# Layer norms of finished batches moved into the producing stage, and wide attention scores formed from each head's own 64 rows

### Which function is being tuned?

```python
def _layernorm(x, axis=-1, eps=1e-05):
    m = jnp.mean(x, axis=axis, keepdims=True)
    v = jnp.var(x, axis=axis, keepdims=True)
    return (x - m) / jnp.sqrt(v + eps)

x = x + L0_attn(_layernorm(x))          # one head
x = x + L0_xattn(ctx, _layernorm(x))    # 16 heads of 8, 154 context keys
x = x + L0_ffn(_layernorm(x))           # 8 experts, routed
x = x + L1_attn(_layernorm(x))          # 16 heads of 8
x = x + L1_xattn(_layernorm(x), ctx)
x = x + L1_ffn(_layernorm(x))           # one gated network
x = x + L2_attn(_layernorm(x))          # state space scan; ends in a layer norm of its own, * gamma + beta
x = x + L2_xattn(_layernorm(x), ctx)
x = x + L2_ffn(_layernorm(x))           # 8 experts; adds its normed input too
x = x + L3_attn(_layernorm(x))
x = x + L3_xattn(_layernorm(x), ctx)    # "wide": 16 heads of 64
x = x + L3_ffn(_layernorm(x))           # 8 experts

# L3_xattn
Q = einsum('bsd,hdk->bhsk', queries, WQ) + bQ;  K = einsum('btd,hdk->bhtk', keys, WK) + bK
scores = einsum('bhsk,bhtk->bhst', Q, K) / sqrt(64)
attn = softmax(where(causal_ok & pad_ok, scores, -1e6))
```

### What was edited?

All blocks share one set of norm tiles (`net.n`), and `net.normed` says how many batches of them the block before has left finished. The cross attention computes the norms of batches 0 and 1 in six pieces between its row maxima, and that of batch 2 in its tail; the narrow attention computes those of batches 0 to 2 in its tail; the scan block does so for the norm that ends the scan. The next block norms only batch 3 (`early` = 3), and TensorE may transpose the other batches at once. This holds for the blocks after the three cross attentions (three expert routers), after the two narrow attentions (the cross attention of layer 1 and the block ahead of the wide attention), and for the end of the scan. The blocks after expert stages norm all four, as before. In the router block the transposes have four PSUM banks in place of two, ScalarE writes the rounded copy `x_hi` that VectorE wrote, and the end of the scan adds beta on GpSimd.

In the wide attention each head's scores come from a matmul over its own 64 rows and 154 keys, heads j = 0, 2 in one bank and j = 1, 3 in the other; the masks of both banks follow behind all four matmuls.

```diff
-def vector_layernorm(dve, ch, xin, xn, n, done=None):
-    for t in range(n.tiles):
+def vector_layernorm(dve, ch, xin, xn, n, done=None, first=0):
+    lo = first * QT
+    for t in range(lo, n.tiles):
         last = dve.bn_stats(n.stats[:, t, :], xin[:, t, :])
...
+PIECES = 6
+def vector_norm_piece(dve, ch, xin, n, lo, hi, i):
+    at = slice(lo, hi)
+    if i == 0:
+        for t in range(lo, hi):
+            last = dve.bn_stats(n.stats[:, t, :], xin[:, t, :])
+        ch.link(last)
+    elif i == 1:
+        for t in range(lo, hi):
+            last = dve.bn_aggr(n.aggr[:, t, :], n.stats[:, t, :])
+        ch.link(last)
+    elif i == 2:
...
+    elif i < PIECES - 1:
+        for _ in range(2 if i == 3 else 1):
+            ch.link(dve.tensor_tensor(n.sq[:, at], n.rstd[:, at], n.rstd[:, at], ALU.mult))
...
+    else:
+        for t in range(lo, hi):
+            last = dve.tensor_scalar(n.xn[:, t, :], xin[:, t, :], n.aggr[:, t, 0:1], n.rstd[:, t:t + 1], ALU.subtract, ALU.mult)
+        ch.link(last)
@@ narrow_block, vector, tail @@
+            dve.wait_ge(sem("x_added"), B - 1)
+            ahead_tiles = (B - 1) * QT
             for n in range(done, LAST):
+                for i in (0, 1) if n < LAST - 1 else (2, 3, 4, 5):
+                    vector_norm_piece(dve, ch, net.x, net.n, 0, ahead_tiles, i)
                 normalise(n)
...
+    net.normed = B - 1
@@ cross_block, vector @@
-            vector_layernorm_of(dve, ch, net.x, k.n, 0, QT).then_inc(sem("xn_ready"), 1)
+            if not early:
+                vector_layernorm_of(dve, ch, net.x, k.n, 0, QT).then_inc(sem("xn_ready"), 1)
...
-            vector_layernorm_of(dve, ch, net.x, k.n, QT, B * QT).then_inc(sem("xn_ready"), 1)
+            vector_layernorm_of(dve, ch, net.x, k.n, max(early, 1) * QT, B * QT).then_inc(sem("xn_ready"), 1)
...
                 maximum(c)
+                if n % GROUPS == 0 and n >= 2 * GROUPS and i < PIECES:
+                    e = n // GROUPS - 2
+                    if i == 0:
+                        dve.wait_ge(sem("x_added"), e + 1)
+                        dve.wait_ge(sem("xT_done"), B)
+                    vector_norm_piece(dve, ch, net.x, k.n, e * QT, (e + 1) * QT, i)
...
+            dve.wait_ge(sem("x_added"), B - 1)
             for n in range(done, LAST):
                 normalise(n)
+                for i in range(2):
+                    vector_norm_piece(dve, ch, net.x, k.n, (B - 2) * QT, (B - 1) * QT, 2 * (n - done) + i)
...
+    net.normed = B - 1
@@ Wide and wide_block @@
-        self.kk = sb("kk", [P, HEADS, KPAD])
+        self.kk = sb("kk", [P, HEADS // 2, KPAD])
...
-                dve.scalar_tensor_tensor(k.kk[:, 2 * c:2 * c + 2, 0:S2], over(ps[2 + c % 2][:, 0:S2], 1, 2), w("x3_bk")[:, c:c + 1],
-                                         over(w("halfsel"), 2, S2), ALU.add, ALU.mult).then_inc(sem("kk_ready"), 1)
+                dve.tensor_scalar(k.kk[:, c, 0:S2], ps[2 + c % 2][:, 0:S2], w("x3_bk")[:, c:c + 1], None, ALU.add).then_inc(sem("kk_ready"), 1)
...
-                    last = dve.reduce_max(k.m[:, n % 2, 2 * i:2 * i + 2], ps[2 * (n % 2) + i][:, 0:2 * S2].rearrange("p (h k) -> p h k", h=2), AX)
+                    last = dve.reduce_max(k.m[:, n % 2, i::2], ps[2 * (n % 2) + i][:, 0:2 * S2].rearrange("p (h k) -> p h k", h=2), AX)
...
+                for j in range(GROUP):
+                    c, rows = 2 * g + j // 2, slice(XHD * (j % 2), XHD * (j % 2 + 1))
+                    out = ps[2 * (n % 2) + j % 2][:, j // 2 * S2:(j // 2 + 1) * S2]
+                    pe.matmul(out, k.qT[rows, c, t * P:(t + 1) * P], k.kk[rows, c, 0:S2], start=j < 2, stop=False, skip_group_check=True)
                 for i in range(2):
-                    c = 2 * g + i
                     out = ps[2 * (n % 2) + i][:, 0:2 * S2].rearrange("p (h k) -> p h k", h=2)
-                    pe.matmul(out, k.qT[:, c, t * P:(t + 1) * P], k.kk[:, 2 * c:2 * c + 2, 0:S2], start=True, stop=False)
-                    pe.matmul(out, w("negi"), over(k.mq[:, t, 0:S2], 1, 2), start=False, stop=True).then_inc(sem("scores_done"), 1)
+                    pe.matmul(out, w("negi"), over(k.mq[:, t, 0:S2], 1, 2), start=False, stop=True, skip_group_check=True).then_inc(sem("scores_done"), 1)
@@ router_block @@
+    x_banks = ps[4:8]
...
-            vector_layernorm(dve, ch, net.x, n.xn, n, sem("xn_ready"))
+            vector_layernorm(dve, ch, net.x, n.xn, n, sem("xn_ready"), early)
...
-                    ch.link(dve.tensor_copy(parts.x_hi[:, at], net.xnT_all[:, at]))
-                    ch.link(dve.tensor_tensor(parts.x_lo[:, at], net.xnT_all[:, at], parts.x_hi[:, at].bitcast(F32), ALU.subtract))
+                    dve.wait_ge(sem("x_high"), b + 1)
+                    ch.link(dve.tensor_tensor(parts.x_lo[:, at], x_banks[b][:], parts.x_hi[:, at].bitcast(F32), ALU.subtract))
...
-                nc.scalar.copy(net.xnT_all[:, b * S:(b + 1) * S], ps[6 + b % 2][:]).then_inc(sem("xnT_ready"), 1)
+                nc.scalar.copy(net.xnT_all[:, at], x_banks[b][:]).then_inc(sem("xnT_ready"), 1)
+                if parts:
+                    nc.scalar.copy(parts.x_hi[:, at], x_banks[b][:]).then_inc(sem("x_high"), 1)
...
-                pe.wait_ge(sem("xn_ready"), b + 1)
-                if b >= 2:
-                    pe.wait_ge(sem("xnT_ready"), b - 1)
+                if b >= early:
+                    pe.wait_ge(sem("xn_ready"), b - early + 1)
...
+    net.normed = 0
@@ scan_block, vector, tail @@
+            dve.wait_ge(sem("r_ready"), B - 1)
+            for i in range(3):
+                vector_norm_piece(dve, ch, k.n.xn, k.n, 0, (B - 1) * QT, i)
             apply_gate(B - 1)
+            for i in range(3, PIECES):
+                vector_norm_piece(dve, ch, k.n.xn, k.n, 0, (B - 1) * QT, i)
             residual(B - 1)
@@ scan_finish @@
+        @block.gpsimd
+        def _(pool):
+            pool.tensor_tensor(net.x[:], net.x[:], over(w("m_beta"), 1, B * QT), ALU.add).then_inc(sem("beta_added"), 1)
...
-            ch.link(vector_layernorm(dve, ch, xn, xn, k.n))
+            ch.link(vector_layernorm(dve, ch, xn, xn, k.n, first=B - 1))
             ch.link(dve.tensor_tensor(xn[:], xn[:], over(w("m_gamma"), 1, B * QT), ALU.mult))
-            ch.link(dve.tensor_tensor(xn[:], xn[:], over(w("m_beta"), 1, B * QT), ALU.add))
+            dve.wait_ge(sem("beta_added"), 1)
             ch.link(dve.tensor_tensor(net.x[:], net.x[:], xn[:], ALU.add))
```

More of the change, by code:

```diff
@@ L276, in __init__ @@
         self.coef = self.sb("coef", [P, QT, B, E8])
+        self.n = Norm(self, self.sb, B * QT)
+        self.normed = 0
         self.banks = ctx.enter_context(nc.psum_tensor("banks", [P, 8, 512], F32))
@@ L330, in end_of_block @@
     net.nc.all_engine_barrier()
-def vector_layernorm(dve, ch, xin, xn, n, done=None):
-    for t in range(n.tiles):
+def vector_layernorm(dve, ch, xin, xn, n, done=None, first=0):
+    lo = first * QT
+    at = slice(lo, n.tiles)
+    for t in range(lo, n.tiles):
         last = dve.bn_stats(n.stats[:, t, :], xin[:, t, :])
     ch.link(last)
-    for t in range(n.tiles):
+    for t in range(lo, n.tiles):
         last = dve.bn_aggr(n.aggr[:, t, :], n.stats[:, t, :])
     ch.link(last)
[L347 to L350, removed]
+    ch.link(dve.tensor_scalar(n.var[:, at], n.aggr[:, at, 1], EPS, None, ALU.add))
+    dve.tensor_scalar(n.vh[:, at], n.var[:, at], -0.5, None, ALU.mult)
+    ch.link(dve.tensor_scalar(n.bits[:, at], n.var[:, at].bitcast(I32), 1, None, ALU.logical_shift_right))
+    ch.link(dve.tensor_scalar(n.rstd[:, at].bitcast(I32), n.bits[:, at], -1.0, float(0x5F3759DF), ALU.mult, ALU.add))
     for _ in range(3):
[L352 to L355, removed]
+        ch.link(dve.tensor_tensor(n.sq[:, at], n.rstd[:, at], n.rstd[:, at], ALU.mult))
+        ch.link(dve.tensor_tensor(n.sq[:, at], n.sq[:, at], n.vh[:, at], ALU.mult))
+        ch.link(dve.scalar_tensor_tensor(n.rstd[:, at], n.sq[:, at], 1.5, n.rstd[:, at], ALU.add, ALU.mult))
+    for t in range(lo, n.tiles):
         last = dve.tensor_scalar(xn[:, t, :], xin[:, t, :], n.aggr[:, t, 0:1], n.rstd[:, t:t + 1], ALU.subtract, ALU.mult)
@@ L648, in narrow_project @@
     nc, sem, ps, w = net.nc, net.sem, net.ps, net.w
-    n = Norm(net, sb, B * QT)
+    n = net.n
     full = sb("full", [P, 2, 2, S])
@@ L955, in _ @@
                         done = n - 1
+            dve.wait_ge(sem("x_added"), B - 1)
+            ahead_tiles = (B - 1) * QT
             for n in range(done, LAST):
+                for i in (0, 1) if n < LAST - 1 else (2, 3, 4, 5):
+                    vector_norm_piece(dve, ch, net.x, net.n, 0, ahead_tiles, i)
                 normalise(n)
+            assert LAST - done == 2
             add_output(B - 1)
@@ L1223, in __init__ @@
         self.kind, self.masked = kind, kind in ("row", "add")
-        self.n = Norm(net, sb, B * QT)
+        self.n = net.n
         self.qs = sb("qs", [P, 1])
@@ L1258, in cross_block @@
     nch, nun = CCHUNKS, CUNITS
```

(42 more changed lines are left out.)

### What does the profiler show before the change?

The page is one execution under the profiler, slowest core; times in us unless marked ns, Lnnn a source line. Parts: engine busy times, 40 slices in busy tenths (PEclk is TensorE's granted clock), DMA queues, the critical chain, the costliest instruction groups (busy, mean ns, idle before and its releaser), DMA issues. The chain is left out here.

```text
span 2623.2 us, 35892 instructions
## 1 busy us (share of the span) xinstructions
PE 2103.5 (80%) x11968; PEld 1397.2 (53%) x11992; DVE 1653.1 (63%) x4036; ACT 1028.7 (39%) x2290; POOL 542.7 (21%) x907
## 2 busy tenths in 40 slices
PE   7696999976998796557774995696699878988788
PEld 3354788853555455222332553585343346866677
DVE  5565677764674565569996455456688565555655
ACT  2353222211564452255551343321177633443333
POOL 0341111001110430148882330110211000000000
PEclk8597999986896797679996797798699879999989
DMA  8320000003110420000002310001311100000000
GB/s 316 92 61 16 1 1 1 1 16 106 41 51 21 110 54 1 0 0 1 0 0 88 77 45 7 0 1 42 120 49 41 27 31 1 0 0 0 0 1 17
DMA packets 60049, 94.43 MB, mean 36 GB/s; under 512 B 11313, under 2 KB 33137, under 8 KB 58737
## 3 DMA queue, kind: packets, MB, share of 16 engines
q1 hardware_dynamic: 29792, 55.57, 6.3%
q0 software_dynamic: 29952, 36.45, 5.8%
q10 hardware_dynamic: 144, 0.39, 0.1%
HBM read 65.63 MB, written 31.29 MB: 37 GB/s over the span
## 5 line engine op out<-in xcount | busy, mean ns | idle before, releaser
L904 DVE TENSOR_REDUCE m<-banks 128x1 f32<-128x512 f32 (+3 forms) x512 | 272.4, 583 | 76.7 <-PE banks L1057 50.0
L2435 PEld LDWEIGHTS banks<-w_ffn,eh 128*128 128x128 f32 x2144 | 279.2, 191 | 20.9
L2435 PE MATMUL banks<-w_ffn,eh 128*128 128x128 f32 x2144 | 280.8, 274 | 0.0
L1325 DVE TENSOR_REDUCE m<-banks 128x2 f32<-128x308 f32 x384 | 164.2, 475 | 173.5 <-PE banks L1604 97.9
L1025 ACT ACTIVATE p<-banks 128x512 f32<-128x512 f32 (+3 forms) x512 | 233.9, 522 | 98.4 <-PE banks L1103 58.8
L2423 PE MATMUL banks<-x_hi,w_hi 128*128 128x512 f32 x472 | 210.2, 445 | 18.8 <-PEq L330 18.8
L1055 PE MATMUL banks<-K,Qf 32*128 32x512 f32 (+2 forms) x512 | 180.7, 506 | 37.8 <-PEq L330 32.9
L2424 PE MATMUL banks<-x_lo,w_hi 128*128 128x512 f32 x472 | 188.5, 399 | 0.0
L2425 PE MATMUL banks<-x_hi,w_lo 128*128 128x512 f32 x472 | 187.7, 398 | 0.0
L2405 ACT ACTIVATE et<-banks 128x512 f32<-128x512 f32 x140 | 83.7, 598 | 246.9 <-PE banks L2425 246.9
L1101 PE MATMUL banks<-Q,K 32*128 32x512 f32 (+2 forms) x512 | 151.3, 492 | 15.0 <-ACT p L1025 13.1
(11 more groups left out here) (402 smaller groups left out, 4387.0 us busy)
## 6 DMA issues: line engine op xcount, KB each, us to landing
Qf<-stack_q_plain POOLq DMA_DIRECT2D x48, 256.0 KB, 3.0
Qf<-stack_q_masked POOLq DMA_DIRECT2D x32, 256.0 KB, 3.0
K<-stack_k_self POOLq DMA_DIRECT2D x32, 256.0 KB, 3.1
w_ffn<-ffn_dram SPq DMA_DIRECT2D x1, 6144.0 KB, 36.0
stack_q_plain<-q_hi SPq DMA_DIRECT2D x24, 256.0 KB, 3.5
stack_q_masked<-q_hi SPq DMA_DIRECT2D x16, 256.0 KB, 2.9
stack_k_self<-k_hi SPq DMA_DIRECT2D x16, 256.0 KB, 3.2
K<-stack_k_ctx POOLq DMA_DIRECT2D x48, 80.0 KB, 2.7
```

The costliest lines, as they stand in the source:

```text
L904: ins = dve.reduce_max(k.m[:, t, h:h + 1], bank[:, 0:(t + 1) * P if k.kind == "page" else S], AX)
L1325: dve.reduce_max(k.m[:, t:t + 2, h], first_banks[c % 3][:].rearrange("p (a k) -> p a k", a=2)[:, :, 0:S2], AX).then_inc(sem("max_done"), 1)
L2435: last = pe.matmul(bank[:, t * P:(t + 1) * P], k.h[:, n % RING, t * P:(t + 1) * P], w(down.format(e))[:, i * P:(i + 1) * P], start=(i == 0 ...
```

### How long did it take before?

| what | value |
|---|---|
| median of 3 runs | 2627.68 us |
| profiled execution, its time / its span | 2624.98 us / 2623.2 us |
| busy: TensorE, VectorE, ScalarE, GpSimd | 80%, 63%, 39%, 21% of the span |
| granted TensorE clock, mean of the span | 0.866 |
| granted clock in 240:260 and 1400:1420 us (norms), 2240:2280 us (wide steps) | 0.50 and 0.50, 1.00 |
| start of the first router block to the next block's first work | 238.5 to 258.8 us |
| its first transpose of normed tiles on TensorE | 247.07 us |
| end of the scan block's layer norm: gamma, beta and the sum to x, on VectorE | 2.29 us each |
| VectorE's wait for TensorE before the scan's last residual | 6.4 us |
| one wide step, from one score group to the next | 3.20 us, 64 steps |
| TensorE busy in 2240:2260 us | 19.40 of 20 us |

### What happened to the run time?

Run time went down by 1.1%.

The changed kernel takes 2598.59 us (median of 4 runs, 2594.61 to 2601.28) against 2629.16 us for the kernel before in the same comparison: ratio 0.989, 95% interval 0.9858 to 0.9923, so 1.1% faster. Run again beside the experiments it took 2596.77 us, ratio 0.9899 (0.9864 to 0.9935).

The account below looks back on a forecast made before the run. The prediction took blocks opening with a norm as bound by VectorE alone while TensorE waits. From 2627.7 us it took 44 for these norms, added 5 for delayed scores and 0 for the wide attention: 2589 us, range 2566 to 2612.

Parts of the forecast that it names:

- the chance of 0.79: The probability the prediction gave to the kernel becoming faster by over 1%; within 1% had 0.19, slower 0.02.
- The norms at the start of a block: Where blocks open with VectorE alone and TensorE waiting, each microsecond removed counts: together 44 us gained.
- The router blocks of layers 0 and 2: Routed experts of layers 0 and 2: TensorE starts about 9 us earlier, then takes some 11; gain about 7.5 us each.
- the block ahead of the wide attention: Its opening norm has twelve tiles fewer to do; gain 6.5 us.
- layer 1's cross attention: At its start the first batch needs no norm; gain 5 us.
- Layer 1's router block: Layer 1's expert block, from the norm and the rounded copy taken off VectorE; gain about 9 us.
- The end of the scan: Gain 8.5 us: 6.4 from the norm and 2.3 from the beta pass.
- The last router block: Nothing is normed early for it; gain at most 1 us.
- The norms computed ahead: Tails and scan waits mostly hide them; pieces between the cross attentions' maxima delay some scores; cost 5 us on all.
- The wide attention: Half-height score matmuls and later maxima about even: 0 expected, within 15 us either way over 64 steps.
- The chain: Wide step, last mask over the maxima to the next scores: both maxima following both masks adds 0.27 us.
- The strongest way to end slower: Half-height matmuls don't overlap, wide steps grow 0.6 us (38 us), and pieces stall TensorE 10 us a cross block: 2652 us.

### Why was the prediction right, and which of its terms were not?

The kernel became 1.1% faster, 2629.16 to 2598.59 us, inside the range of 2566 to 2612 around 2589 us, and in the direction forecast; the ratio's interval, 0.9858 to 0.9923, reaches to both sides of the 1% to which the chance of 0.79 was given. The main cause of the measured outcome: six blocks start or end with a layer norm of which three quarters had been done before, and save 39.8 us by the traces (below); the wide attention saves 17.4 us more, of which 14 came back when it alone was undone; and 23.5 us are lost again since the pieces of the norms lie between the row maxima of the cross attentions. 39.8 + 17.4 - 23.5 = 33.7 us (30.3 with the 14), against 30.6 between the medians first measured and 23.7 in a second comparison (2620.48 to 2596.77 us); the rest is within the scatter of untouched blocks and of the wide ones.

- **The norms at the start of a block, forecast at 44 us, gave 39.8.** The reasoning was that only VectorE works there and TensorE waits, so that all of it counts. The router blocks of layers 0 and 2 were put at 7.5 us each and gave 7.9 and 7.3; the block ahead of the wide attention 6.5, and gave 6.3; layer 1's cross attention 5, and its first row maximum came 4.0 us and, when the other batches were prepared, 5.1 us earlier. Layer 1's router block was put at 9 and gave 6.7: the move of the rounded copy to ScalarE, together with four PSUM banks in place of two, is worth only 1.5 us there (15.5 us against 17.1 with all 16 tiles normed in both). The end of the scan was put at 8.5 and gave 6.5, for the reason given under the hardware below. The last router block, put at 1 at most, gave 0.
- **The norms computed ahead, forecast at a cost of 5 us, cost 23.5.** This is the term that was mis-sized most. That they hide in the tails was right: in the tail of layer 1's narrow attention VectorE went from 1.1 to 7.9 us of 20 busy, and the block didn't grow. For the cross attentions' loop the prediction said that pieces between the maxima delay some scores, and put 5 us on all of it without a row to size it. VectorE had next to no slack between the maxima: TensorE may refill a score bank only when its maximum is taken, the eight maxima of a head group follow one another at that pace, and the next queries wait for the last of them. Each of the three cross attentions has two head groups with the pieces of one batch each, 5 us of work. Of these 5 us, 4.6 came back as delay in layer 0's first group, 1.8 of them because TensorE, having waited, ran at half its clock for 6.8 us. The prediction had no term for the clock, and it weighs: the second such group of layer 2 was delayed by 2.0 us in an execution in which it kept full clock and by 5.1 in one of the same kernel in which it ran at half for 6.8 us, and in the profiled execution five of the six groups fell to half. VectorE's real wait in this loop lies behind the negated maxima, 1.5 to 1.8 us a group. With the same pieces moved there the three blocks were 21.2 us shorter and the kernel took 2578.41 us, 18 less than the changed kernel, which was timed in another comparison (by the ratios to the kernel before, 0.9839 and 0.9899, it is 16). With the cross attentions' norms left out altogether it took 2592.07: in these blocks the change as made gained nothing.
- **The wide attention, forecast even within 15 us, gained 14.7 and 2.7 in its preparation; some 14 of the two came back in a run.** The chain was right: the step is the score group plus a fixed rest, which grew by 0.26 us (forecast 0.27) because both maxima now follow both masks. What was mis-sized is the score group. The prediction said that float32 matmuls in two passes with eight weight loads keep most of their time; the overlap of heads on different rows took the group to 1.00 us from 1.38 (1.49 for the same four matmuls without overlap). With all heads on the same 64 rows, which computes other scores in the same amount of work, the eight passes started one by one, each 131 ns, the step was 3.57 us in place of 3.08, and the kernel 32 us slower. With the order of the heads changed so that neighbours share rows the step stayed the same. The plain step gained only 0.12 us, and just 29 of the 60 steps within the batches are plain; the others gained more (4.07 to 3.79 us in twelve, 6.12 to 5.83 in eight). From the first to the last score group of each batch the gain is 10.7 us in all four; the rest of the 14.7 lies mostly between the batches, where one interval was 30.2 us in one execution of the changed work and 33.4 in another. With the wide part alone put back the kernel took 2612.92 us, and its wide blocks with their preparation 14 us more. The 2.7 us of the preparation were overlooked: halving the keys' tile took away its zeroing.
- **That the total was near is luck**: 18 us too little cost and 17 us too little gain nearly cancelled. That the kernel became faster was right for the reason given, the norms alone at block starts.
- **The strongest way to end slower**, put at 2652 us, had two halves. One was half-height matmuls that don't overlap, at 0.6 us a step: they did overlap, and where the run with all heads on one set of rows forbade it, the plain step was 0.37 us longer than before the change and the kernel took 2628.99 us, 1.003 of the kernel before. The other was that the pieces stall TensorE by 10 us a cross attention: that came nearly true, with 8.3, 8.5 and 6.7 us.

The Trainium skill, "TensorE: Matmul & The Clock Gate", section "The mechanism" in the part on packing small matmuls, says that matmuls on different row groups run concurrently. The runs agree: from the first of eight passes to the mask behind them it is 0.73 us on two sets of rows and 1.21 on one. The same section says that matmuls start strictly in program order, which by that rule would have parted the pairs when neighbours shared rows; here they stayed at two each 131 ns, so the measurement differs from the page. The records don't say which head each pass belongs to, so how TensorE comes to these pairs stays open.

### What carries over to other kernels?

Work moved onto an engine that is idle for a third of its time needn't be hidden by that share: look in the order of time for the wait in which the engine is held by the other one, and put the work there (21 us of block times between two places for the same instructions here). Where a producer may refill a buffer only after a short consumer step, work put between two such steps can hold up both engines, and here it cost TensorE's clock as well. A block that opens with a one-engine prologue behind a barrier is the opposite case: of 44 us forecast there 39.8 came back.

### What did the runs show of the hardware that was not expected?

- **A large GpSimd operation held a short VectorE one.** At the end of the scan, GpSimd adds beta to all of x while VectorE does its first short steps. After the change:

```profile
1394.94 3.81 POOL L2889 TENSOR_TENSOR x<-x,w_attn 128x2048 f32<-128x2048 f32 x1 [12.15 <-ACTq L2885]
...
1396.27 2.50 DVE L347 TENSOR_SCALAR var<-aggr 128x4 f32<-128x4 f32 x1
1398.81 0.17 DVE L348 TENSOR_SCALAR vh<-var 128x4 f32<-128x4 f32 x1
```

  An operation over 4 elements a partition took 2.50 us, to within 0.03 us of the end of GpSimd's; its like behind it took 0.17. That is the 2 us by which this block gained less than forecast. The statistics ahead of it, which began beside the same GpSimd operation, were not held (0.87 us for four tiles, as elsewhere). The first router block shows it again beside a shorter GpSimd operation: another one over 4 elements takes 0.58 us and ends within 0.03 us of GpSimd's.

```profile
250.14 0.72 POOL L2383 TENSOR_TENSOR w_lo<-w_ffn,w_hi 128x256 fp32r<-128x256 f32 x1
250.31 0.58 DVE L352 TENSOR_TENSOR sq<-rstd 128x4 f32<-128x4 f32 x1
```

  The Trainium skill, "SBUF — State Buffer", section "SBUF: two separate sides", describes such a thing: VectorE and GpSimd share a pair of ports, and when a GpSimd operation holds it, a VectorE operation in a mode with two ports or with two inputs in SBUF waits for its end. The times agree with it; the trace doesn't record the mode, and no run here tried it apart.

- **The granted clock fell after pauses of 1.3 us and less.** With two batches' pieces TensorE went to half its clock twice within layer 0's cross attention, for 6.8 and 3.4 us, after stretches of 4 us in which it was busy for 2.48 and 2.74 and its longest pause was 1.3 us. It did so twice in layer 1's and once in layer 2's (twice there in another execution). Without pieces, or with them in VectorE's wait, it held full clock in layer 0's from 131 to 233 us, and in the other two it didn't fall either until their last 4 us.

- **The pairing of matmuls on different rows didn't depend on their order in the program**, as told above.
